# Inverse edge counts multiplied into finished sums instead of loaded per step, and sums cleared by another engine

## The edit

The one-hot matrix is no longer multiplied by inverses, so no inverse row is loaded per step. The table of inverses becomes one row of 25,600 values. After the last step it is loaded in 13 pieces of up to 2,048 values, each broadcast to 128 partitions: the first piece at the start of the stage into its own buffer, the others into four slots of the rings once all steps are done. VectorE multiplies each piece into the sums in place, and TensorE's products of a chunk wait for its two pieces; the root products of all chunks go first. `arena` is cleared by ScalarE, by a copy scaled with 0 for each chunk: for the first stage while the first norm runs, for the second as each chunk's products are done. In the first stage VectorE clears the last two chunks.

```diff
+PIECE = CW // 2 * R
+NPC = -(-NP * R // PIECE)
...
-        ring_inv = sb("ring_inv", [P, H8, SEG])
+        inv_first = sb("inv_first", [P, PIECE])
-        inv_tab = nc.dram_tensor("inv_table", (NB * (P // WB), SEG), F32).ap()
+        inv_tab = nc.dram_tensor("inv_table", (1, NP * R), F32).ap()
...
+        inv_pieces = [inv_first[:, :]] + [rings[:, j * PIECE:(j + 1) * PIECE] for j in range(4)]
...
-        def inverses_seen(ph, h):
-            return 16 * (HALVES_B * ("rel0", "rel1").index(ph) + h)
+        def piece_slot(j):
+            return 0 if j == 0 else 1 + (j - 1) % 4
+        def piece_cols(j):
+            return slice(PIECE * j, min(PIECE * (j + 1), NP * R))
+        def pieces_seen(ph, j):
+            per_layer = sum(piece_slot(i) == piece_slot(j) for i in range(NPC))
+            return 16 * (per_layer * RELS.index(ph) + sum(piece_slot(i) == piece_slot(j) for i in range(j + 1)))
...
                 for j, v in enumerate((bias1, bng, bnb)):
                     sp.dma_start(bnc[:, j:j + 1], v[layer].rearrange("(f a) -> f a", a=1)).then_inc(ev(f"{ph}.row{j}"), 16)
+            def load_inverses(ph, j):
+                cols = piece_cols(j)
+                n = cols.stop - cols.start
+                sp.dma_start(inv_pieces[piece_slot(j)][:, 0:n], inv_tab[0:1, cols].broadcast_to([P, n])).then_inc(inv_in[piece_slot(j)], 16)
             def load_edge_rows(ph):
-                def edge_rows(h, k, s, tile):
-                    sp.dma_start(ring_xe[:, s, :], xe[bass.ds(tile * P, P), :]).then_inc(xe_in[s], 16)
-                def inverses(k, window):
-                    sp.dma_start(ring_inv[:, k, :], inv_tab[bass.ds(window, 1), :].broadcast_to([P, SEG])).then_inc(inv_in[k], 16)
                 def half(h, i, par):
                     tiles = registers(sp, tileB, h, NT)
-                    windows = registers(sp, blkB, h - 1, NBB)
                     for k in range(H8):
+                        s = par * H8 + k
                         sp.wait_ge(ev(ph + ".step_done"), at(ph + ".step_done", H8 * h + k + 1))
-                        edge_rows(h, k, par * H8 + k, tiles[k])
-                        inverses(k, windows[k])
-                tiles = registers(sp, tileB, 0, NT)
-                for k in range(H8):
-                    sp.wait_ge(ev(ph + ".step_done"), at(ph + ".step_done", k + 1))
-                    edge_rows(0, k, k, tiles[k])
-                with sp.Fori(0, HALVES_B // 2) as i:
-                    half(2 * i + 1, i, 1)
-                    half(2 * i + 2, i + 1, 0)
-                windows = registers(sp, blkB, HALVES_B - 1, NBB)
-                for k in range(H8):
-                    sp.wait_ge(ev(ph + ".step_done"), at(ph + ".step_done", 16 + H8 * (HALVES_B - 2) + k + 1))
-                    inverses(k, windows[k])
+                        sp.dma_start(ring_xe[:, s, :], xe[bass.ds(tiles[k] * P, P), :]).then_inc(xe_in[s], 16)
+                load_inverses(ph, 0)
+                halves(sp, HALVES_B, half)
+                sp.wait_ge(ev(ph + ".step_done"), at(ph + ".step_done", 16 + SB))
+                for j in range(1, NPC):
+                    if j > 4:
+                        sp.wait_ge(ev(ph + ".piece_scaled"), at(ph + ".piece_scaled", j - 3))
+                    load_inverses(ph, j)
             load_rel(0)
             store_table("sum", H[:, :, :], h_tab, "ln0.ready")
             sp.wait_ge(ev("invT_made"), at("invT_made", 2))
             for r in range(R):
-                sp.dma_start(inv_tab.rearrange("(b q) (r n) -> r b q n", b=NB, r=R)[r], invT[:, r, :].rearrange("b (q n) -> b q n", q=P // WB))\
+                sp.dma_start(inv_tab.rearrange("a (b q r n) -> (a r) b q n", b=NB, q=P // WB, r=R)[r], invT[:, r, :].rearrange("b (q n) -> b q n", q=P // WB))\
                   .then_inc(ev(f"inv_stored{r}"), 16)
             store_table("rel0", H[:, :, :], h_tab, "ln1.ready")
             sp.wait_ge(ev("list1.made"), at("list1.made", 1))
...
                 nc.gpsimd.iota(t, pattern=pattern, base=0, channel_multiplier=cm, **kw).then_inc(ev("iotas"), 1)
             for ph in PHASES:
                 att = ph in ("att0", "att1")
-                if ph in ("rel0", "rel1"):
-                    middle = (NCK - 2) * CW * R
-                    for lo, hi, chunks in ((0, middle, NCK - 2), (middle, R * NP - NP, NCK)):
-                        if ph == "rel0":
-                            pool.wait_ge(ev("arena_free"), at("arena_free", 1))
-                        else:
-                            pool.wait_ge(ev("rel0.chunk_done"), at("rel0.chunk_done", chunks))
-                        nc.gpsimd.memset(arena[:, lo:hi], 0.0).then_inc(ev(ph + ".zeroed"), 1)
                 table, ring = (kv_tab, ring_kv) if att else (h_tab, ring_g)
                 pool.wait_ge(ev(ph + ".table"), at(ph + ".table", 16))
                 if ph == "rel1":
...
                 act.activation(st[:, 2, :], st[:, 1, :], ACT.Sqrt, bias=eps_col[:, :], scale=1.0 / D).then_inc(ev(name + ".root"), 1)
 
+            def zero_chunk(ph, c):
+                cols = chunk_sums(c)
+                act.activation(arena[:, cols], eps_col[:, :].broadcast_to([P, cols.stop - cols.start]), ACT.Copy, scale=0.0).then_inc(ev(ph + ".zeroed"), 1)
+
             def gather_indices(ph, tab):
 
                 def half(h, i, par):
...
+            act.wait_ge(ev("arena_free"), at("arena_free", 1))
+            for c in range(NCK - 2):
+                zero_chunk("rel0", c)
...
                     relus(2 * i + 1, 1)
                 relus(HALVES_B - 1, 0)
+                if l == 0:
+                    for c in range(NCK - 1):
+                        act.wait_ge(ev("rel0.chunk_done"), at("rel0.chunk_done", c + 1))
+                        zero_chunk("rel1", c)
                 act.wait_ge(ev(ph + ".var"), at(ph + ".var", 1))
                 act.activation(tiny[:, 2:3], tiny[:, 1:2], ACT.Sqrt, bias=eps_col[:, :], scale=1.0 / N).then_inc(ev(ph + ".root"), 1)
                 act.wait_ge(ev(ph + ".scaled"), at(ph + ".scaled", 1))
                 for c in range(NCK):
                     act.activation(featT[:, chunk_cols(c)], bank[c][:, 0:chunk_width(c)], (ACT.Relu, ACT.Identity)[l],
                                    bias=tiny[:, 7:8], scale=tiny[:, 6:7]).then_inc(ev(ph + ".normed"), 1)
+                if l == 0:
+                    zero_chunk("rel1", NCK - 1)
             norm_root("ln2")
             act.wait_ge(ev("deg.made"), at("deg.made", 1))
             act.activation(st[:, 2, :], st[:, 3, :], ACT.Sqrt).then_inc(ev("deg.root"), 1)
...
                 windows = acc1.rearrange("p (w r n) -> p r w n", r=R, n=WB)
                 for c in range(NCK):
+                    nc.tensor.matmul(bank[c][:, 0:chunk_width(c)], wrel[:, R, :], featT[:, chunk_cols(c)], start=True, stop=False)
+                for c in range(NCK):
                     n, w0 = chunk_width(c), CW // WB * c
+                    pe.wait_ge(ev(ph + ".piece_scaled"), at(ph + ".piece_scaled", min(2 * c + 2, NPC)))
                     for r in range(R):
-                        nc.tensor.matmul(bank[c][:, 0:n], wrel[:, r, :], windows[:, r, w0:w0 + n // WB, :], start=(r == 0), stop=False)
-                    nc.tensor.matmul(bank[c][:, 0:n], wrel[:, R, :], featT[:, chunk_cols(c)], start=False, stop=True).then_inc(ev(ph + ".chunk_done"), 1)
+                        last = nc.tensor.matmul(bank[c][:, 0:n], wrel[:, r, :], windows[:, r, w0:w0 + n // WB, :], start=False, stop=(r == R - 1))
+                    last.then_inc(ev(ph + ".chunk_done"), 1)
                 for c in range(NCK):
                     pe.wait_ge(ev(ph + ".normed"), at(ph + ".normed", c + 1))
                     for j, b in enumerate(range(NB)[chunk_blocks(c)]):
...
             normalise("ln1", H[:, :, :], X[:, :, :])
             for l, ph in enumerate(("rel0", "rel1")):
+                begin(ph)
                 if l == 0:
-                    v.memset(scratch, 0.0).then_inc(dve_done, own.up())
-                begin(ph)
-                dve.wait_ge(ev(ph + ".zeroed"), at(ph + ".zeroed", 2))
+                    v.memset(arena[:, chunk_sums(NCK - 2).start:], 0.0).then_inc(dve_done, own.up())
+                    dve.wait_ge(dve_done, own.count())
+                dve.wait_ge(ev(ph + ".zeroed"), at(ph + ".zeroed", NCK - 2 if l == 0 else NCK))
                 def produce(h, i, par, k):
                     s = par * H8 + k
                     step = H8 * h + k
                     dve.wait_ge(ev(ph + ".step_done"), at(ph + ".step_done", step + 1))
-                    dve.wait_ge(inv_in[k], inverses_seen(ph, h + 1))
-                    v.scalar_tensor_tensor(ring_oh2[:, s, :], iota_key[:, :, :].rearrange("p r n -> p (r n)"), locB[:, bass.ds(step, 1)],
-                                           ring_inv[:, k, :], ALU.is_equal, ALU.mult).then_inc(ev(ph + ".hot_made"), 1)
```

(24 more changed lines are left out.)

## The computation

```python
def _rgcn_edge_conv(h, xe, src, dst, etype, w, rt, b):
    m = jax.nn.relu(h[src] + xe)
    n = h.shape[0]
    seg = etype * n + dst
    sums = jax.ops.segment_sum(m, seg, num_segments=R * n)
    cnt = jax.ops.segment_sum(jnp.ones((m.shape[0],), m.dtype), seg, num_segments=R * n)
    mean = sums / jnp.maximum(cnt, 1.0)[:, None]
    hr = mean.reshape(R, n, -1)
    out = jnp.einsum('rnd,rdo->no', hr, w)
    out = out + h @ rt + b
    return out
...
h = x
for l in range(L):
    h = _rgcn_edge_conv(h, xe, src, dst, edge_type, weight[l], root[l], bias[l])
    h = _batch_norm(h, bn_gamma[l], bn_beta[l])
    if l != L - 1:
        h = jax.nn.relu(h)
```

## The kernel as it stood

| what | value |
|---|---|
| time, median of 3 | 4620.51 us (4606.86 to 4621.11) |
| the profiled execution: its own time, its span | 4635.58 us, 4633.5 us |
| busy shares of the span | PE 67%, PEld 44%, POOL 62%, DVE 59%, ACT 20% |
| mean granted TensorE clock | 0.659 |
| inverse rows `ring_inv<-inv_table` | 1040 loads of 128 KB |
| edge rows `rings<-in_edge_attr` | 1040 loads of 64 KB |
| store of the key-value table `kv_table<-arena` | 3200 KB, 10.9 us from issue to landing |
| products of the sums (L696, L697), first stage | 1485.19 to 1536.49 us |
| VectorE's subtraction of 128x3200 (L920) | 3.48 us |
| VectorE's tensor-scalar 128x4 and 128x1 beside gathers (L1216) | median 0.15 us |

### Profiler output for the unedited kernel

One profiled execution on the slowest core, in us unless ns is written; L12 is line 12 of the kernel. 1 busy time (PEld: TensorE's weight loads), 2 busy tenths in 40 slices (PEclk: granted clock), 3 DMA queues, 4 the chain that ended last, 5 costly groups with the idle time before them and its releaser, 6 DMA issues.

```text
span 4633.5 us, 75002 instructions
## 1 busy us (share of the span) xinstructions
PE 3125.6 (67%) x11624; PEld 2051.6 (44%) x11625; DVE 2752.2 (59%) x8791; ACT 907.5 (20%) x3449; POOL 2873.2 (62%) x2908
## 2 busy tenths in 40 slices
PE   5888856767677676667775666645766665676675
PEld 5777743333333333333333333324555553555554
DVE  5222246666665466666642222267888885878877
ACT  0000002222221122222210000013444442222222
POOL 3777766666664566666606777725666662666664
PEclk7555555555656655655575555558889897888887
DMA  2111227887786488887822121103333331333322
GB/s 66 53 52 52 53 54 171 178 174 173 177 178 120 107 180 177 177 175 180 177 27 54 52 52 52 52 19 106 89 90 92 89 89 60 87 87 88 89 87 74
DMA packets 439378, 475.91 MB, mean 103 GB/s; under 512 B 82042, under 2 KB 377396, under 8 KB 439348
## 3 DMA queue, kind: packets, MB, share of 16 engines
q1 hardware_dynamic: 331828, 224.79, 22.8%
q0 software_dynamic: 107520, 250.80, 20.3%
HBM read 460.45 MB, written 14.81 MB: 103 GB/s over the span
## 4 chain that ended last, share of the span: by engine, by line
POOL 20%; issue 18%; SPq 17%; PE 15%; DMA 14%; DVE 9%; ACT 3%; DVEq 2%; POOLq 0%; ACTq 0%; PEldq 0%
POOL rings L458 20%; SPq L366 8%; DMA ring_inv<-inv_table 7%; SPq L363 7%; DMA rings<-kv_table,idx 3%; PE bank L685 3%; DMA rings<-h_table,idx 3%; PE bank L776 2%; PE bank L696 2%; SPq L320 2%; ACT arena L572 2%; PE bank L718 1%; PE bank L621 1%; DVE arena L1194 1%; PE bank L746 1%
## 5 line engine op out<-in xcount | busy, mean ns | idle before, releaser
L458 POOL DMA_INDIRECT rings<-h_table,idx x1968 | 1902.5, 967 | 1029.7 <-issue 715.5
L685 PE MATMUL bank<-rings 128*128 128x256 f32 x2080 | 1079.9, 655 | 511.6 <-ACT rings L519 490.0
L458 POOL DMA_INDIRECT rings<-kv_table,idx x928 | 931.8, 1004 | 620.6 <-issue 353.7
L943 DVE TENSOR_TENSOR arena<-bank,arena 128x256 f32 (+2 forms) x1504 | 571.2, 380 | 945.4 <-PE bank L621 446.9
L685 PEld LDWEIGHTS bank<-rings 128*128 128x128 f32 x2080 | 494.7, 294 | 1095.9 <-DVE arena L943 927.6
L621 PE MATMUL bank<-rings 128*128 128x128 f32 x1856 | 722.8, 494 | 329.1 <-DMA rings<-h_table,idx 263.8
L1014 DVE SCALAR_TENSOR_TENSOR rings<-iota_key,locB,ring_inv 128x256 f32<-128x256 f32 x1040 | 500.7, 481 | 487.0 <-DMA ring_inv<-inv_table 402.9
L621 PEld LDWEIGHTS bank<-rings 128*128 128x128 f32 x1856 | 468.8, 314 | 526.3 <-DMA rings<-h_table,idx 371.5
L519 ACT ACTIVATE rings<-rings 128x128 f32<-128x128 f32 x1040 | 320.9, 309 | 1074.7 <-DVE rings L1018 1067.6
L746 PE MATMUL bank<-arena,rings 128*128 x1888 | 312.8, 316 | 153.0 <-ACT rings L559 152.9
L953 DVE TENSOR_TENSOR rings<-iota,locA 128x256 f32<-128x256 f32 x936 | 396.5, 425 | 2.1 <-PEq L610 0.8
(11 more groups left out here) (187 smaller groups left out, 2497.3 us busy)
## 6 DMA issues: line engine op xcount, KB each, us to landing
ring_inv<-inv_table SPq DMA_DIRECT2D x1040, 128.0 KB
rings<-in_edge_attr SPq DMA_DIRECT2D x1040, 64.0 KB
rings<-h_table,idx POOLq DMA_INDIRECT x1968
rings<-kv_table,idx POOLq DMA_INDIRECT x928
kv_table<-arena SPq DMA_DIRECT2D x2, 3200.0 KB, 10.9
h_table<-H SPq DMA_DIRECT2D x2, 1600.0 KB, 7.1
h_table<-arena SPq DMA_DIRECT2D x1, 1600.0 KB, 7.1
out<-X SPq DMA_DIRECT2D x1, 1536.0 KB, 6.9
```

Source lines behind the costliest of these rows:

```text
L458: nc.gpsimd.indirect_dma_start(out=ring[:, s, :], out_offset=None, in_=table, in_offset=bass.IndirectOffsetOnAxis(ap=idx[:, par, k:k + 1], ...
L685: nc.tensor.matmul(bank[k][:, 0:SEG], ring_xe[:, s, :], ring_oh2[:, s, :], start=True, stop=True)\
L943: v.tensor_tensor(a, bank[(per * par + k) % 8][:, 0:width], a, ALU.add).then_inc(ev(ph + ".added"), 1)
```

## Forecast, written ahead of the run

The prediction took GpSimd's gathers to bound the relation steps once the loads were gone. Steps -250, tails +24 and clears -6 summed to -232 us, giving 4,388 us, between 4,335 and 4,455.

## On the chip

Change in run time: -5.4%.

The changed kernel took 4365.6 us, median of four runs (4363.1 to 4367.7), against 4615.5 us (4606.9 to 4621.1) for the kernel before: a ratio of 0.946, 95% interval 0.9441 to 0.9479. Its profiled execution has a span of 4360.9 us. (The table ahead of the prediction has the median of the first three of those four runs of before.) The profiled execution of before (4635.6 us) was 20 us above the median of four, so the two profiles differ by 273 us, the medians by 250.

What follows compares the result with a forecast made beforehand.

Steps and rivals of the forecast that it cites:

- The step: Relation stages: without the 128 KB load, GpSimd's gather sets 1.27 us per step instead of 1.51; 125 us per stage, 250 saved.
- The rival: Relation steps: new one-hot and gather exclude each other, 1.73 us per step, about 4,880 us; chance of slower 0.03.
- issue and landing of the inverse rows: Relation stages before the change: these held 44% in a stretch of the chain of waits; GpSimd's gathers were not named.
- The tail: After each relation stage's last step: piece loads and VectorE's multiplications add 12 us per stage, 24 in all.
- the fall of its clock that was feared: Products after the relation steps: if TensorE waits for pieces, its clock may fall; no separate size given.
- The clears: Relation stage starts: without GpSimd's clears the second gains about 6 us; ScalarE's clears use up the first's gain.

## Review

### Why the prediction was right

The main cause is the load of 128 KB of inverse counts for each of 1,040 steps. With that load alone taken out of the kernel before it went from 4657.8 to 4383.1 us, 275 us. The whole change gave 250 us in the first comparison (4615.5 to 4365.6 us) and 4655.3 - 4355.8 = 299 us in a later one. In the profiles the two relation stages, from first gather to first product, took 1587.2 us before, 1355.2 us with the load alone taken out, and 1333.3 us with the whole change: 232 of 254 us are the load's.

- *The step.* The prediction held that without the load GpSimd's gather sets the pace, near 1.27 us per step in place of 1.51, worth 125 us per stage and 250 in all. That mechanism held: the gathers went from 1.498 and 1.480 us each to 1.259 and 1.263, and GpSimd then waited no longer than 0.3 us for anything. The stage before, which gathers the same rows without inverses, had already shown the pace that was left (1.245 us) in the profile of before. Of the 254 us, 236 are this pace; the other 18 the prediction did not have, as the first product came 12 us after the last gather in place of 20 and 22.
- *Luck in the size.* With the load alone taken out the gathers ran at 1.28 us, slower than the 1.27 forecast; it is the new one-hot that brought them to 1.26. With the old three-operand one-hot put back into the changed kernel, multiplying by ones, a gather took 974 ns instead of 948, the two stages 1353.1 us instead of 1324.8, and the kernel 4381.5 us instead of 4355.8. The new form is worth some 26 us, a term that the prediction did not have: its 1.27 us allowed for contention of no named kind.
- *The rival.* The way to a slower kernel was that the new one-hot and the gathers shut each other out, at 1.73 us per step. The steps at 1.26 us rule that out, and the run with the old one-hot shows the opposite.
- *What about the load was dear.* The prediction named issue and landing of the inverse rows together, 44% of the chain of waits. They are not alike. With the same issues and waits but 16 of 128 partitions loaded, the kernel took 4398.5 us, and with all 128 partitions but rows an eighth as long 4467.4 us. By the two stages, counted one cut after the other, 160 us went with seven eighths of the bytes, 39 us with seven eighths of the packets, and 33 us with the issues and the remaining 16 KB. (The two middle kernels ran once each, and the first step compares profiles from different sets of runs. By the whole times the three are 190, 69 and 15 us, but the stages behind, which no cut touches, differ by up to 30 us between these runs.) The bytes moved are the larger part; the issues are the smaller one.
- *Rows and rates.* The stage's rows of 512 B and 1 KB moved at 172 GB/s with the DMA engines 0.80 busy, the pieces' rows of 8 KB at 401 GB/s and 0.96. The Trainium skill, "DMA: Bandwidth & Descriptors", section "Why small descriptors are slow (HBM only)", gives each packet a fixed overhead; these rates agree in direction. The 39 us between the two loads of 16 KB are not shown to be that overhead, since eight times the packets kept the engines busy no longer per step (0.54 against 0.56 us).
- *The tail.* The prediction added 12 us per stage for loading and multiplying the pieces, 24 in all, with transfers bounded by the stage's 172 GB/s and a faster store. This term was mis-sized: it is zero. Products took 51.4 and 50.1 us against 51.3 and 50.3 before (the prediction's 52 us is 51.3 in the trace). The 12 MB that came late moved at 401 GB/s in 30 us, the first piece was there already, the root products filled the first 7 to 8 us, and VectorE's 2.2 us per piece stayed ahead of TensorE's 6.9 us per two pieces. TensorE did not wait, and the fall of its clock that was feared did not come: the granted clock over the products was 0.95 and 0.97 of full speed in the two stages, before and after.
- *The clears.* The prediction gave 6 us for them at the start of the second relation stage, and nothing at the start of the first, where ScalarE's clears were to use up the gain. That is nearly what came: the profiles show 6.8 us at the second start and 2.2 at the first, where ScalarE's five clears (17.6 us) now stand ahead of its copies and gather indices. With GpSimd's clears put back into the changed kernel, VectorE's small operation stood 9.36 and 9.35 us and the two starts together took 12 to 13 us longer.

Over the terms -250 + 24 - 6 = -232 was forecast and -250 measured. The two profiles, which lie 23 us further apart than the medians, show -254, 0 and -9 for the same terms. The tail that cost nothing is what the forecast had wrong most; the step's -250 came out in size partly by the new one-hot.

### What to carry to other kernels

Look for a stage in the same trace that already runs without the cost in question: its pace is a better forecast than any share of a chain. A factor that is the same for a whole sum belongs behind the sum: here 1,040 loads of 128 KB in short rows, 136 MB, became 26 MB in long ones. Before a tail is priced, price its transfers by rows of the length that they will have, and ask what the engine that ends the tail has to do in the meantime. Before a forecast is called confirmed, ask what else the change did to the operation that sets the pace: here the shorter one-hot, which only drops a multiplication, went with shorter gathers beside it.

### What the runs showed of the hardware

- A gather issued by GpSimd took 974 or 975 ns beside a VectorE operation that reads two tensors (128x256, float32, 477 ns), in both kernels in which it stood without the loads, and 947, 948 and 955 ns in three profiles beside the form that reads one (369 to 387 ns). As GpSimd set the pace, 26 ns per gather became 26 us on one chip. The Trainium skill, "GPSIMD Engine Reference", section "Specifications", says that GpSimd shares its SBUF interfaces with VectorE, with contention from VectorE's operations that have two SBUF inputs; these runs agree in direction and give a size, though the form with two inputs is also the longer one.
- GpSimd's memset held some of VectorE's small operations until it was done: one tensor-scalar operation took 9.36 us, to 672.38, where the memset of 128x20480 ended at 672.35, and takes 0.18 us without it. Operations with two inputs just ahead of it took 0.20 to 0.21 us beside the same memset, so not every form was held.
- SyncE's queue led the chain of waits (52% on its two issuing lines) in the run with 16 partitions, and yet taking the inverse loads away altogether, with one of those two lines, gained 0.02 to 0.03 us per step: another limit, the gather, lay just below.
- Transfers with as many packets but an eighth of the bytes were waited for (36% of the chain) while the DMA engines were 0.40 busy. A low DMA share did not mean that landings were free.
- The kernel before took 4615.5, 4657.8 and 4655.3 us in three sets of runs, the last two on different chips, the changed kernel 4365.6 and 4355.8 us in the first set and in the last: 40 us up for the one and 10 us down for the other. A gain is best quoted with the time of before from the same set. Why the kernel before differs was not tried.
